# Attention stage: the loop starts on half of the first batch's first stacks, and the second batch is prepared inside it

### What is the reference?

```python
kqv = x @ W_kqv.T
k, q, v = split(kqv, 3, axis=2)            # 16 heads of 8
q = q * cos + rotate_half(q) * sin         # rope; the same for k
k = k * cos + rotate_half(k) * sin
q, k = rms_norm(q, q_norm_w), rms_norm(k, k_norm_w)   # w * x / (rms + 1e-6)
scores = einsum('bhtd,bhsd->bhts', q, k) / sqrt(8)
att = softmax(where(causal, -inf, scores))
y = einsum('bhts,bhsd->bhtd', att, v)
return y @ W_proj.T                        # added to x
```

### What does the change do?

TensorE and ScalarE enter the loop when the four groups of batch 0 are split. The first two stores are counted apart, and behind them the first 512 tokens of head group 0's stacks are loaded; the first two steps use only those, the third waits for the rest. Batch 1's tiles are only copied out of PSUM by ScalarE before the loop. Their rope and sums run on VectorE and GpSimd beside the loop's start, GpSimd squares them too; the root is a Newton iteration on VectorE instead of ScalarE's Sqrt (behind unit 0 and 1), normalisation follows behind unit 1, transposes go to bank 6 behind units 2 and 4, and the splits are made by VectorE alone. Batch 1's stacks are waited for by head group, and a second branch (not taken) stands in TensorE's and VectorE's streams inside the loop. Batch 1's `kq` and `YT` share the tile `XT`.

```diff
+        KQ = [x.rearrange("p (t c) -> p t c", t=TB) for x in (v["kq"], XT[:, :])]
+        kq = lambda t: KQ[t // TB][:, t % TB, :]
+        rot = [v[f"rot{b}"].rearrange("p (i c) -> p i c", i=2) for b in range(B)]
+        sq = [v[f"sq{b}"].rearrange("p (i c) -> p i c", i=2) for b in range(B)]
...
+        rest = [v[f"rest{b}"].rearrange("p (i c) -> p i c", i=2) for b in range(B)]
+        ss = [v[f"ss{b}"].rearrange("p (t h) -> p t h", t=TB) for b in range(B)]
+        root_of, rough, power = (v["rest1"][:, TB * 32 * n:TB * 32 * (n + 1)].rearrange("p (t h) -> p t h", t=TB) for n in range(3))
+        rr = [v["rr0"].rearrange("p (t h) -> p t h", t=TB), root_of]
...
-        YT = v["YT"]
+        YT = XT
...
+        LATE = (2, 4)
+        TURN_AFTER = [ENDS[u] + n for u in LATE for n in (0, 2)]
...
-        stacked = lambda b, hg: "stack_1" if b else f"stack_0{hg}"
+        stacked = lambda b, hg: f"stack_{hg}"
...
+                def load_stack(b, hg, ts):
+                    pair = slice(HG // 2 * hg, HG // 2 * (hg + 1))
+                    for k, dst in enumerate((Qs, Ks)):
+                        src = scr[k].rearrange("(h r d) m t -> (r d m) h t", r=2, d=AD)
+                        sp.dma_start(dst[:, pair, ts], src[:, pair, ts]).then_inc(sem(stacked(b, hg), i), 16)
...
+                                         ).then_inc(sem("scr_half" if n < 2 else "scr", i), 16)
+                        if n == 2:
+                            sp.wait_ge(*at("scr_half", i, 16 * 2 * len(SAME)))
+                            sp.wait_ge(sem("lanes"), 16 * 2 * B)
+                            load_stack(0, 0, slice(0, HALF))
+                    sp.wait_ge(*at("scr", i, 16 * len(SAME) * (4 * b + 2)))
...
                         if (b, hg) == (0, 1):
...
+                        load_stack(b, hg, slice(HALF if (b, hg) == (0, 0) else T * b, T * (b + 1)))
...
-                for s_, (b, hg, qc, kts, last_) in enumerate(STEPS):
+                    nc.gpsimd.tensor_tensor(kq(t), kq(t), rot[t // TB][:, t % 2, :], ALU.add).then_inc(sem("kq", i), 1)
+                def squared(t):
+                    rotated(t)
+                    if t - TB >= 2:
+                        pool.wait_ge(*at("ss", i, t - 1))
+                    pool.wait_ge(*at("kq", i, t + 1))
+                    nc.gpsimd.tensor_tensor(sq[1][:, t % 2, :], kq(t), kq(t), ALU.mult).then_inc(sem("sq", i), 1)
...
+                for t in range(TB):
+                    rotated(t)
+                for t in range(TB, TB + 6):
+                    squared(t)
+                t = TB + 6
+                for s_ in range(len(STEPS)):
                     if masked(s_):
...
+                        causal(s_)
+                        if t < NT:
+                            squared(t)
+                            t += 1
...
+                    dst = kq(t).rearrange("p (h d) -> p h d", d=AD)
+                    if t < TB:
+                        dve.wait_ge(*at("kqvp", i, t + 1))
+                        src = ps[:, 4 + t % 4, 0:2 * D].rearrange("p (h d) -> p h d", d=AD)
+                    else:
+                        dve.wait_ge(*at("Va", i, t + 1))
+                        src = dst
+                    r_ = rot[t // TB][:, t % 2, :].rearrange("p (h d) -> p h d", d=AD)
...
-                    ins.then_inc(sem("roped", i), 1)
+                    if t >= TB:
+                        link(ins)
+                    nc.vector.tensor_tensor(dst, src, cos.unsqueeze(1).broadcast_to([P, 2 * AH, AD]), ALU.mult
+                                            ).then_inc(sem("roped", i), 1)
+                def newton_guess():
+                    link(nc.vector.tensor_scalar(rough.bitcast(mybir.dt.int32), ss[1].bitcast(mybir.dt.int32), -0.5, 1597463007.0 + 1.5 * 2 ** 23,
+                                                 ALU.mult, ALU.add))
+                def newton_step():
+                    link(nc.vector.tensor_tensor(power, rough, rough, ALU.mult))
+                    link(nc.vector.scalar_tensor_tensor(out=power, in0=power, scalar=0.5 / AD, in1=ss[1], op0=ALU.mult, op1=ALU.mult))
+                    link(nc.vector.scalar_tensor_tensor(out=rough, in0=power, scalar=-1.5, in1=rough, op0=ALU.add, op1=ALU.mult))
+                def newton_root():
+                    link(nc.vector.scalar_tensor_tensor(out=rr[1], in0=rough, scalar=-1.0 / AD, in1=ss[1], op0=ALU.mult, op1=ALU.mult))
...
                 def normalise(b):
                     of_b = slice(TB * b, TB * (b + 1))
-                    dve.wait_ge(*at("rms", i, b + 1))
...
+                        dve.wait_ge(*at("rms", i, 1))
+                    link(nc.vector.scalar_tensor_tensor(out=rr[b], in0=rt[:, 1, of_b].unsqueeze(2).broadcast_to([P, TB, 32]),
+                                                        scalar=RMS0_EPS, in1=rr[b], op0=ALU.mult, op1=ALU.add))
+                    link(nc.vector.reciprocal(rr[b], rr[b]))
...
+                turned = lambda n: ps[:, n if n < 4 else 6, :]
...
+                def late_parts(n):
+                    parts, ts, k = parts_of(n)
+                    dve.wait_ge(*at("kqT", i, n + 1))
+                    nc.vector.tensor_scalar(parts[:, 0, ts], turned(n), attw[:, AW_NWT + k:AW_NWT + k + 1], None, ALU.mult
+                                            ).then_inc(sem("part1", i), 1)
+                    rest_of(n)
+                    dve.wait_ge(*at("rest", i, n + 1))
+                    nc.vector.tensor_copy(parts[:, 1, ts], rest[1][:, n % 2, :]).then_inc(sem("part2", i), 1)
+                    third_part(n)
...
                 square_sums(TB - 2)
-                rope(TB)
                 square_sums(TB - 1)
                 normalise(0)
                 for n in range(4):
                     rest_of(n)
                     if n:
                         third_part(n - 1)
-                    if n < 3:
-                        rope(TB + 1 + n)
-                        if n:
-                            square_sums(TB + n - 1)
                 third_part(3)
-                for t in range(TB + 4, NT):
-                    rope(t)
-                    square_sums(t - 2)
-                square_sums(NT - 2)
-                square_sums(NT - 1)
-                normalise(1)
-                for n in range(4, 8):
-                    rest_of(n)
-                    if n > 4:
-                        third_part(n - 1)
-                third_part(7)
                 def row_maxima(b):
...
                     dve.wait_ge(*at("scrm", i, 48 * (b + 1)))
                 unbounded = dve.value_load(flag[0:1, 0:1], min_val=0, max_val=1)
+                for t in range(TB, TB + 6):
+                    rope(t)
+                    if t > TB + 1:
+                        square_sums(t - 2)
+                square_sums(TB + 4)
+                square_sums(TB + 5)
                 with dve.If(unbounded > 0):
-                    dve.wait_ge(*at("scr", i, 16 * 4 * len(SAME) * B))
-                    for b in range(B):
-                        row_maxima(b)
+                    row_maxima(0)
+                rope(NT - 2)
+                rope(NT - 1)
+                def between(u):
+                    if u == 0:
+                        square_sums(NT - 2)
+                        square_sums(NT - 1)
+                        dve.wait_ge(*at("ss", i, NT))
+                        newton_guess()
+                    elif u == 1:
+                        for _ in range(3):
+                            newton_step()
+                        newton_root()
+                        normalise(1)
+                    elif u in LATE:
+                        late_parts(4 + 2 * LATE.index(u))
+                        late_parts(5 + 2 * LATE.index(u))
+                    elif u == ADD_AT[0]:
+                        with dve.If(unbounded > 0):
+                            dve.wait_ge(*at("scr", i, 16 * len(SAME) * 6))
+                            row_maxima(1)
...
-                def squares(t):
...
-                    if t >= 2:
-                        act.wait_ge(*at("ss", i, t - 1))
-                    nc.scalar.activation(sq[:, t % 2, :], kq[:, t, :], ACT.Square).then_inc(sem("sq", i), 1)
...
+                def unrotated(t):
+                    act.wait_ge(*at("kqvp", i, t + 1))
+                    nc.scalar.activation(kq(t), ps[:, 4 + t % 4, 0:2 * D], ACT.Copy)
+                    values(t)
...
-                root(0)
-                squares(TB)
+                act.wait_ge(*at("ss", i, TB))
+                nc.scalar.activation(rr[0], ss[0], ACT.Sqrt, scale=1.0 / AD).then_inc(sem("rms", i), 1)
+                for t in range(TB, TB + 4):
+                    unrotated(t)
                 part(0, 0)
                 for n in range(4):
                     if n < 3:
                         part(0, n + 1)
                     part(1, n)
-                    if n < 3:
-                        squares(TB + 1 + n)
                 for t in range(TB + 4, NT):
```

(126 more changed lines are left out.)

31 lines of the change are left out of this document (8 added, 23 removed).

### What did one profiled run look like?

The page is one execution under the profiler, slowest core; times in us unless marked ns, Lnnn a source line. Parts: engine busy times, 40 slices in busy tenths (PEclk is TensorE's granted clock), DMA queues, the critical chain, the costliest instruction groups (busy, mean ns, idle before and its releaser), DMA issues. The chain is left out here.

```text
span 793.7 us, 13275 instructions
## 1 busy us (share of the span) xinstructions
PE 628.3 (79%) x4658; PEld 468.1 (59%) x4658; DVE 450.9 (57%) x1411; ACT 428.7 (54%) x815; POOL 317.6 (40%) x416
## 2 busy tenths in 40 slices
PE   7789777369999995189786699999359668999990
PEld 4767674122222222176686599999357667999980
DVE  7773859831123126876758255556458773555572
ACT  5564534579999997255426444435234553434450
POOL 1133353212323231161424657756330055776553
PEclk9789999759999999599997799999859867999995
DMA  8211000577100000030003676667300058666555
GB/s 331 101 61 49 1 2 0 171 249 272 55 2 1 1 2 1 0 110 0 2 2 61 226 238 217 187 211 214 123 0 1 2 126 278 187 210 218 174 162 166
DMA packets 36470, 87.61 MB, mean 110 GB/s; under 512 B 5168, under 2 KB 20144, under 8 KB 35376
## 3 DMA queue, kind: packets, MB, share of 16 engines
q1 hardware_dynamic: 31280, 76.13, 28.9%
q0 software_dynamic: 5120, 10.58, 5.1%
HBM read 69.75 MB, written 16.94 MB: 109 GB/s over the span
## 5 line engine op out<-in xcount | busy, mean ns | idle before, releaser
L2003 PE MATMUL ps<-arena 128*128 128x256 f32 (+1 forms) x768 | 154.4, 353 | 2.7 <-issue 1.3
L1536 ACT ACTIVATE arena<-ps,arena 128x256 f32<-128x256 f32 (+1 forms) x192 | 84.0, 438 | 127.3 <-issue 77.2
L2003 PEld LDWEIGHTS ps<-arena 128*128 128x128 f32 x768 | 128.9, 196 | 18.0 <-issue 3.4
L1483 ACT ACTIVATE arena<-ps 128x1024 f32<-128x1024 f32 x144 | 132.5, 1339 | 2.2 <-PE ps L1893 1.9
L1007 DVE SCALAR_TENSOR_TENSOR arena<-ps,arena 128x256 f32<-128x256 f32 (+1 forms) x192 | 84.2, 439 | 81.4 <-ACT arena L1536 79.6
L638 POOL DMA_INDIRECT yd<-arena,wqk x80 | 78.7, 983 | 67.7 <-DVE arena L1029 56.8
L602 POOL DMA_INDIRECT arena<-xs,wqk x80 | 77.6, 970 | 31.4 <-issue 15.2
L589 POOL TENSOR_SCALAR_AFFINE_SELECT arena<-arena 128x512 f32<-128x512 f32 x64 | 39.9, 636 | 106.3 <-ACT arena L1483 106.3
L2014 PE MATMUL ps<-arena 128*128 128x128 f32 x640 | 79.5, 275 | 2.0 <-DVE arena L1029 2.0
L1916 PE MATMUL ps<-arena 128*32 128x512 f32 (+3 forms) x768 | 79.5, 502 | 1.0
L2014 PEld LDWEIGHTS ps<-arena 128*128 128x128 f32 x640 | 75.2, 192 | 2.5 <-issue 2.4
(11 more groups left out here) (296 smaller groups left out, 1160.7 us busy)
## 6 DMA issues: line engine op xcount, KB each, us to landing
arena<-in_wall SPq DMA_DIRECT2D x48, 836.0 KB, 4.6
arena<-slots SPq DMA_DIRECT2D x2, 2048.0 KB, 8.0
arena<-scr_q SPq DMA_DIRECT2D x8, 512.0 KB, 6.9
arena<-scr_k SPq DMA_DIRECT2D x8, 512.0 KB, 7.7
arena<-yd SPq DMA_DIRECT2D x8, 512.0 KB, 5.6
xs<-Xn SPq DMA_DIRECT2D x8, 260.0 KB, 5.4
scr_q<-arena SPq DMA_DIRECT2D x4, 384.0 KB, 4.4
scr_k<-arena SPq DMA_DIRECT2D x4, 384.0 KB, 3.8
```

The source lines that it names most:

```text
L1483: nc.scalar.activation(Pa[:, n0:n0 + FILL, :], ps[:, bank:bank + FILL, :], ACT.Exp, scale=AD ** -0.5).then_inc(sem("exp", i), 1)
L1536: nc.scalar.activation(sl[:, k % 3, 0:rows], ps[:, k % 3, 0:rows], ACT.Silu, bias=raw[:, slot, EW_BA + f:EW_BA + f + 1]).then_inc(sem("sil ...
L2003: ins = mm(ps[:, bank, 0:rows], raw[:, slot, w + P * f:w + P * (f + 1)], xTt[:, j % 2, 0:rows], start=True, stop=True)
```

### What were the times without the change?

| quantity | value |
|---|---|
| median time | 794.81 us |
| profiled execution, time / span | 795.62 us / 793.7 us |
| mean granted clock of TensorE | 0.898 |
| busy PE / DVE / ACT / POOL over the span | 79% / 57% / 54% / 40% |
| first exponential of the attention loop starts | 168.18 us |
| loads of the stacks, issue to landing (scr_q, scr_k) | 6.9 us, 7.7 us |
| stores to the scratch, issue to landing (scr_q, scr_k) | 4.4 us, 3.8 us |

### What was expected?

The prediction took ScalarE's exponentials to bound the attention stage: 794.8 us less 11 us (13 us earlier start minus a 2 us stall) plus 2 us for bubbles gave 785.8, told as 786 us, range 781.5 to 791.5.

### Did it help?

The edit cost 0.99% of the run time.

The kernel after takes 801.33 us (median of 10 runs, 797.98 to 809.84) against 794.0 us before (10 runs beside them); the ratio is 1.0099, 95% interval 1.0063 to 1.0135. It is slower by 1.0%, where about 1.1% faster was forecast (786 against 794.81 us). The profiled execution took 799.74 us, span 797.9 us.

A forecast was written before the change was run, and what follows sets the result against it.

The forecast's parts named there:

- lump on VectorE: Batch 1's Newton steps, reciprocal and multiplies behind unit 1: some 9 us, where about 8.4 us pass until unit 2 ends.
- 9 us net: Whole kernel: 11 us gained by the earlier loop start less 2 us for bubbles, from 794.8 to 785.8 us.
- ScalarE bounds the stage, so the end is the first exponential plus the gaps: Attention stage after preparation: 144 exponentials busy 132.5 us, so it ends about 135 us after the first starts, if gapless.
- First exponential near 155, 13 us earlier: Loop start: half loads issued near 150, landing after about 5 us; first exponential near 155 instead of 168.18.
- Stall of about 2 us behind the half stack: Loop start: half stack feeds four exponentials, 3.7 us; the rest, loaded near 155.6, lands near 161, stalling about 2 us.
- 2 us for bubbles, the branch in the middle among them: Inside the loop: 2 us charged for all bubbles from batch 1's work, as TensorE has slack and scores run ahead.
- Three fills ahead: TensorE's loop: scores are issued three fills before the exponentials need them, a reason to charge only 2 us for bubbles.
- Batch 1's stacks land some 10 us before they are needed: Middle of the loop: batch 1's stack loads should be complete some 10 us ahead of their use.
- The strongest way to a slower kernel: Loop: late transposes hold TensorE behind crowded VectorE, masks slow; 4 us lost per batch 0 head group, about 800 us; slower 0.07.

### Why was the prediction wrong?

The forecast was 786 us; measured were 801.3 us. The main cause: the second batch's work was put inside a loop whose engines run in order, behind two branches that jump over long code and behind a lump on VectorE, and the exponentials, which bound the stage, waited 14.6 us for these three (6.28 + 3.97 + 4.35), where the forecast had charged 2 us for all bubbles in the loop. With only the code under the branches shortened the kernel took 790.1 us, 0.5% less than the kernel before; with the ropes moved ahead of the first branch, the second branch left out and the Newton steps moved by one unit it took 785.2 us, 0.8% less than before, and the stage was 9.3 us shorter than before, close to the 9 us net that was forecast. For the second branch and the Newton steps, each mended alone, the times do not stand clear of the changed kernel's noise (ratios 1.0057 and 1.0067 to the kernel before, the changed kernel 1.0099); there the closed gaps in the traces are the evidence.

- **"ScalarE bounds the stage, so the end is the first exponential plus the gaps": right.** The exponentials' busy time stayed at 133 us, and start and gaps alone give the later end: 11.6 us earlier, 18.2 us of gaps instead of almost none.
- **"First exponential near 155, 13 us earlier": right within 2 us.** It came at 156.59 instead of 168.18, as the half loads were issued at 152.16 and not at 150; they landed about 3 us after issue and not 5.
- **"Stall of about 2 us behind the half stack": somewhat small.** It was 2.48 + 0.90 us, as the rest of the stack was issued at 157.78 and not at 155.6; TensorE ran at a granted clock of 0.50, the 1.2 GHz level, from 156.6 to 173.9 us, after 9.4 us without a matmul. With the three places below mended, the stage was 3.5 us longer when the loop waited for the whole stack, so by the trace starting early paid.
- **"2 us for bubbles, the branch in the middle among them": this is the step that failed.** Three terms were in it or missing from it:
  - *The first branch was not counted.* It stood in VectorE's stream in the kernel before as well, ahead of the loop, where VectorE then waited 12.45 us for its first unit; there its time was hidden. The change put two ropes behind it, a mask of GpSimd behind the squares of those ropes, and value matmuls behind the mask: VectorE issued nothing for 6.56 us (6.53 and 6.26 us in two other traces with this order), and the exponentials stood 6.28 us. With the two ropes ahead of the branch this gap was 0.17 us and the ratio to the kernel before fell from 1.0099 to 1.0028.
  - *The middle branch cost 3.97 us.* TensorE issued nothing for 2.17 us; without it both gaps went and the stage was 3.5 us shorter.
  - *The lump on VectorE was seen and priced too low.* The Newton steps, the reciprocal and the multiplies of the second batch, all behind unit 1, took 10.6 us (187.10 to 197.68) against 9, in room of 6.9 us (to 193.96, when unit 2's value matmuls ended) and not 8.4; so it overran by 3.7 us, where the forecast's own figures give 0.6. The transposes waited 3.56 us, and the gap was 3.63 us, so the scores issued ahead covered hardly anything: TensorE stopped at 194.85 and ScalarE ran dry at 196.18, 1.3 us later. "Three fills ahead" holds right after the scores are issued and not at the end of a step, where the transposes stand. With the Newton steps behind unit 0 the gap was gone.
- **"Batch 1's stacks land some 10 us before they are needed": too generous, at no cost.** The first pair's second load was issued at 227.33 and landed after 5.7 us, at about 233; TensorE's projection ended at 237.47, some 4 us later, and with the branch behind it left out the scores followed without a wait.
- **The strongest way to a slower kernel** named a crowded VectorE and slowed masks, with about 800 us. The time came out there, but the crowding made only 4.35 us of the 14.6; GpSimd's masks were hardly slowed (0.652 us each, before 0.636), only issued late.

Why a branch that is not taken into its body costs so much was tested by cutting both bodies from 128 blocks to one: the pauses of 6.56 and 2.17 us vanished, the branches still in place. So the length of what is jumped over decides. For VectorE the traces also point to code being fetched: of the two DMA queues that the profile calls "instruction", the one in the row below moved one packet within the 6.56 us (DMA queues between 160.80 and 167.35 us), two within VectorE's 12.45 us of waiting in the kernel before, where a like branch stands, and none in the corresponding 6.6 us with short bodies.

```profile
q14 instruction: 1, 0.01, 0.3%
```

Which engine that queue serves is not shown. In TensorE's 2.17 us no packet of any instruction queue moved, so for TensorE the cause rests on the shortened bodies alone. The Trainium skill, "Runtime: NRT & Kernel Launch", section "Instruction fetch mechanics", says that instructions are fetched in sequence and that a taken branch to a target outside the fetched window stalls until the target has been fetched; by that rule a long body stalls and a short one does not, and the two traces agree. "Advanced Engine Details and Errata" of the Trainium skill, section "Control Flow Timing", gives about 51 ns for a branch and 108 ns for compare-and-branch; the trace with short bodies agrees in so far as no pause shows.

Open: why VectorE's pause was three times TensorE's. In both stretches the DMA engines were nearly full with stacks (views by windows of the changed kernel: stretch and its length, busy us of PE, PEld, DVE, ACT and POOL, granted clock, DMA share, GB/s). With short bodies their load at the same two places was alike (0.89 and 1.05) and no pause showed, so the load alone does not make a pause; how far it lengthens one was not tried.

```profile
160.80:167.30 6.50, 3.87 (x16) 0.49 (x16) 0.00 (x0) 3.56 (x4) 0.14 (x1) 0.50 0.90 280
...
237.50:239.60 2.10, 0.00 (x0) 0.00 (x0) 1.94 (x9) 0.19 (x1) 0.00 (x0) 1.00 1.05 393
```

### What carries over to other kernels?

When work is moved into a loop bound by one engine, follow it through every engine's order, not its busy time: what stands ahead of it there, and what then stands behind it, down to the engine that bounds. A branch over long code can be a pause of microseconds even when its body is not run (here 6.6 and 2.2 us); put it where its engine would be idle and leave nothing needed soon behind it. Look-ahead covers only what is left of it at the point of the wait, so look at how long the bounding engine ran on after the feeding one had stopped, and split a lump over the idle stretches that lie before it.

### What did the runs show of the hardware?

- A branch that jumped over 128 score blocks held VectorE for 6.56 us and TensorE for 2.17 us (in another run 1.99 and a further 1.15 us); with one block in the body no pause showed on either.
- With a long body jumped over, a packet of the DMA queues called "instruction" moved within VectorE's pause; with a short one none did.
- The rope's small product took 0.28 us on tiles read from PSUM; on tiles read from SBUF it took 0.28 us in some and up to 0.84 us in others, where it began beside an operation of GpSimd and ended just behind it (150.47 against 150.32 us in the rows below). The Trainium skill, "SBUF — State Buffer", section "SBUF: two separate sides", says that VectorE with two SBUF inputs and a GpSimd operation that reads SBUF lock each other out of a shared port pair for a whole instruction. The trace agrees in these rows (timelines of VectorE and of GpSimd in the changed kernel):

```profile
149.44 0.28 DVE L1163 TENSOR_TENSOR arena<-XT,consts 128x128 f32<-128x128 f32 x1
149.64 0.83 DVE L1165 TENSOR_TENSOR arena<-XT,consts 128x128 f32<-128x128 f32 x1
```

```profile
149.60 0.72 POOL L593 TENSOR_TENSOR XT<-XT,arena 128x256 f32<-128x256 f32 x1 [14.26 <-DVE XT L1169]
```
